# Moving layer-norm passes and values from VectorE and GpSimd to ScalarE, and bias additions into TensorE, in an attention and expert kernel

## The chip, the cores and the metric

One core of a Trainium2 chip runs the kernel. The metric is device microseconds of one execution; lower is better. The time before is the median of three runs. One more execution was taken with the hardware profiler; its rows are read here.

## What is computed

The input is 4096 tokens of 64 channels (64 rows of 64 tokens). Two blocks follow each other, both with a residual; biases are not zero.

```
xh  = (x - mean) / sqrt(var + 1e-6)                 # over the 64 channels
qkv = xh @ w_in.T + b_in                            # 4 heads of 16
s   = q @ k.T / 4, |i - j| <= 16 inside a row       # banded softmax
t   = x + softmax(s) @ v @ w_out.T + b_out
th  = (t - mean) / sqrt(var + 1e-5)
h   = th @ W_gat                                    # graph attention over 262144 edges
scores = layernorm(aggregate of h over edges)       # top 2 of 4 experts, softmax
out = t + sum over e of gate[e] * (gelu(th @ W1[e] + b1[e]) @ W2[e] + b2[e])
```

The edges have to be sorted by destination before the graph attention. Only the sort of the edge keys, the banded attention, `th`, `h` and a part of the experts run in the stage that the change touches.

## The kernel before, in words

The 32 tiles of 128 tokens go through the attention stage in 8 pairs of two units (`PAIR_T` = 4 tiles; turned, a pair is 128 partitions by 256 columns). Each engine has its own program, written out in order; engines meet through semaphores. On TensorE and ScalarE the first and last pair are written out and the middle ones are a loop over two pairs; VectorE's eight pairs are all written out.

One pair `i`, in the order of the work: TensorE turns the normalised tokens `xh` (`tokens`, L826), ScalarE copies them to SBUF (`tokens`, L651), TensorE makes queries, keys and values (`projections`, L834), ScalarE adds the biases of queries and keys (`queries_keys`, L656). TensorE makes scores with the band added (L857, L862); VectorE takes the maximum and subtracts it (L1256, L1257) for each of two halves `c`; ScalarE takes the exponential (L669); TensorE turns the result (L875), ScalarE copies it (L672), TensorE multiplies it with the values `vb` (L883); VectorE divides by the sum (L1266, L1269); TensorE turns that (L894), ScalarE copies it (L676), TensorE multiplies by `wout` (L899). VectorE adds this to the residual (L1279, called y here) and computes the second normalisation: mean (L1280, L1281), centred tokens (L1282), squares (L1283), their sum (L1284); GpSimd makes `(var + eps) ** -0.5` (L576, L577, on 4 elements a partition); VectorE multiplies (L1287); TensorE turns the tokens (L917) and ScalarE copies them (L686, L687). The router product `h` (L849) and the expert layers of the pair before (L790, gelu L632, L801, copy L637) stand between these on TensorE and ScalarE.

GpSimd prepares each pair: `xh` from the first statistics (L568, L569) and `t_sb` = x + b_out (L570). VectorE adds the value bias in `values` (L1237). The bias `b2` of the second expert layer enters as a matmul (L796) of ones with three bf16 parts of it, which VectorE makes in `bias_parts` (L1070).

VectorE's other work is a filler, `beside_attention` (L1175): the statistics of the later tokens, the bias parts, the edge keys, and then the local steps of a bitonic sort (`exchange`, L1126, instructions on L1141 and L1142). It is a generator that yields its cost in units; `sort_on` (L1186), called ten times a pair, runs it until a share of all `work` proportional to the count of calls is spent. So the place and the share of the filler in VectorE's program are set by these calls. After the eighth pair, VectorE counts the keys (L1298 and on), and the merge of the sort begins with all other stages (node records, gathers, graph attention, output) behind it.

Of the kernel before, what the change touches and what calls it, by code (L numbers as in the profile page):

```python
# [28 lines left out]
P = 128  # L29
# [49 lines left out]
PARTS = 96  # L79
NROW = 208  # L80
# [24 lines left out]
def build(nc, x, edges, w_in_t, w_out_t, w_gat, w1, w2, b2row, cols, rows, ident, band, iota, out):  # L105
    with ExitStack() as ctx:
# [20 lines left out]
        b2_sb = sb("b2_sb", [PARTS, EXPERTS * C])  # L127
        b2_part = [sb(f"b2_part_{k}", [PARTS, EXPERTS * C], BF16) for k in range(3)]
        b2_rows = sb("b2_rows", [PARTS, 2, PAIR_T, 2 * C], BF16)
# [46 lines left out]
        xh, o_sb, cen, sq, th = (sb(n, [P, PAIR_T, C]) for n in ("xh", "o_sb", "cen", "sq", "th"))  # L176
        tT_late = sb("tT_late", [P, PAIRS // 2, UTOK])
        mu2, var2, rs2 = (sb(n, [P, PAIR_T]) for n in ("mu2", "var2", "rs2"))
# [88 lines left out]
        xb_ready, parts_ready = sem("xb_ready"), sem("parts_ready")  # L267
# [274 lines left out]
        def _(pool):  # L542
# [19 lines left out]
            lp = Chain(pool, pool_attn)  # L562
            lv = Chain(pool, pool_var2)

            def normalized(i):
                lp.turn(i, 1)
                ts = bass.ds(i * PAIR_T, PAIR_T)
                lp(nc.gpsimd.tensor_tensor(xh[:, :, :], x_sb[:, ts, :], bcast(st_m[:, ts], 2, C), ALU.subtract))  # L568
                nc.gpsimd.tensor_tensor(xh[:, :, :], xh[:, :, :], bcast(rs1[:, ts], 2, C), ALU.mult).then_inc(xh_ready, 1)  # L569
                nc.gpsimd.tensor_tensor(t_sb[:, ts, :], x_sb[:, ts, :], bcast(row[:, ROW_BO:ROW_BO + C], 1, PAIR_T),  # L570
                                        ALU.add).then_inc(xb_ready, 1)

            def second_rs(i):
                lv.turn(i, 1)
# [5 lines left out]
            pool.wait_ge(s_const, 16 * NCONST)  # L580
            normalized(0)
            first_rs(1)
            with pool.Fori(0, PAIRS - 1) as i:
                turn_wait(pool, xT_ps, i + 1)
                normalized(i + 1)
                second_rs(i)
            second_rs(PAIRS - 1)
# [35 lines left out]
        def _(act):  # L623
# [26 lines left out]

            def tokens(i):  # L651
# [12 lines left out]

            def pair(i, odd, m, k, more):

                for c in range(2):
# [21 lines left out]
            act.sem_inc(ffy_sb, 1)  # L689
            tokens(0)  # L690
            queries_keys(0)
            pair(0, 0, None, None, True)
# [3 lines left out]
            pair(PAIRS - 1, 1, PAIRS // 2 - 1, 0, False)  # L696

# [75 lines left out]
        def _(pe):  # L773
# [19 lines left out]
            def second_layer(n, e):  # L793

                if e % 2 == 0:
                    nc.tensor.matmul(psZ.rearrange("p i e c -> p (i e c)"), ones_b[:, :],  # L796
                                     b2_rows[:, e // 2].rearrange("p i c -> p (i c)"), start=True, stop=False,
                                     skip_group_check=True)
# [940 lines left out]
```

## Time and profile before

| | us |
|---|---|
| median of 3 runs (577.62 to 582.91) | 582.87 |
| the profiled execution, its time | 580.88 |
| its span, first to last instruction | 579.0 |
| VectorE busy in the span | 455.6 (79%) |
| TensorE busy (weight loads apart) | 339.0 (59%) |
| GpSimd busy | 184.2 (32%) |
| ScalarE busy | 160.5 (28%) |

Times in rows are microseconds from the span's start unless marked ns. PE is TensorE's matmul side, PEld its weight loads, DVE is VectorE, ACT ScalarE, POOL GpSimd, SP SyncE. A group's row has line, engine, operation, output and input with their shapes, the count, then busy time and the mean of one in ns, then the idle time of the engine just before and what ended most of it. L1279 is line 1279 of the kernel before. Ends of matmuls are modelled. A row of the timeline may merge several instructions (x4), and neighbours on one engine can overlap a little.

### The profile page before, as it was taken

Reading aid. Unit: us, or ns where it says so; the run is one execution under the profiler, and the core shown is the slowest. Engines: PE = TensorE matmul, PEld = TensorE weight load, DVE = VectorE, ACT = ScalarE, POOL = GpSimd, SP = SyncE. Lnnn points to the kernel's source line nnn. Section 1 sums busy time; section 2 is a strip of 40 time slices with the busy share of each in tenths; the row PEclk is TensorE's granted clock in tenths of the full one; section 3 lists DMA queues with packets and bytes.
Section 4 is the critical chain, followed back from the end, with each engine's and each line's share of the span. In section 5 each row is a group of like instructions: output and inputs, shape, how many; then the busy total and the mean of one; then the engine's idle time right before and its main releaser. Section 6 shows DMA issues by size and latency. Waiting matters only on the chain.

```text
span 579.0 us, 7355 instructions
## 1 busy us (share of the span) xinstructions
PE 339.0 (59%) x2501; PEld 261.3 (45%) x2502; DVE 455.6 (79%) x1153; ACT 160.5 (28%) x241; POOL 184.2 (32%) x203
## 2 busy tenths in 40 slices
PE   2566867675667655686357867597667647615000
PEld 1334544444444434464235555487566646604000
DVE  2889799898899898877787668988895865673596
ACT  2233433333333333122122206044422413400000
POOL 3060302020202000200000177777777777710300
PEclk9999999565655575555555556575777567566555
DMA  8100000000000000030000110000101001100012
GB/s 223 67 1 1 1 1 1 0 1 0 0 0 1 0 0 1 1 23 10 1 1 0 31 12 9 9 9 9 9 9 10 8 8 10 11 3 2 1 25 49
DMA packets 21471, 8.04 MB, mean 14 GB/s; under 512 B 17493, under 2 KB 21045, under 8 KB 21173
## 3 DMA queue, kind: packets, MB, share of 16 engines
q1 hardware_dynamic: 17077, 6.13, 4.8%
q0 software_dynamic: 4352, 1.40, 2.9%
q8 instruction: 21, 0.34, 0.3%
q14 instruction: 21, 0.17, 0.1%
HBM read 5.75 MB, written 1.77 MB: 13 GB/s over the span
## 4 chain that ended last, share of the span: by engine, by line
DVE 42%; POOL 23%; PE 14%; issue 12%; ACT 5%; DMA 1%; SPq 1%; DVEq 1%; POOLq 0%; ACTq 0%
POOL room L604 21%; DVE room L1141 9%; DVE room L1142 8%; PE ps L993 2%; PE ps L801 2%; PE ps L957 2%; PE ps L899 2%; DVE y_all L391 2%; ACT L632 2%; PE ps L790 1%; DVE dense L1257 1%; PE ps L875 1%; DVE vb L1237 1%; DVE mx_a L1256 1%; POOL n1a L618 1%
## 5 line engine op out<-in xcount | busy, mean ns | idle before, releaser
L604 POOL DMA_INDIRECT room<-node_records,idx x136 | 137.7, 1012 | 133.3 <-DMA idx<-sorted_src 92.2
L1141 DVE TENSOR_TENSOR room<-room 128x128 f32<-128x128 f32 (+3 forms) x223 | 88.7, 398 | 5.4
L1142 DVE TENSOR_TENSOR room<-room 128x128 f32<-128x128 f32 (+3 forms) x223 | 88.0, 394 | 0.0
L801 PEld LDWEIGHTS ps<-w_sb,hh 128*128 128x128 f32 x256 | 58.6, 326 | 7.3 <-issue 5.2
L576 POOL TENSOR_SCALAR var<-var 128x4 f32<-128x4 f32 x8 | 4.5, 557 | 173.0 <-DVE var L1284 172.9
L801 PE MATMUL ps<-w_sb,hh 128*128 128x64 f32 x256 | 59.3, 413 | 0.0
L993 PE MATMUL ps<-room,dense 128*128 128x144 f32 x272 | 51.6, 362 | 11.5 <-DVE room L1518 11.5
L993 PEld LDWEIGHTS ps<-room,dense 128*128 128x128 f32 x272 | 48.5, 256 | 12.2 <-DVE room L1518 12.2
L875 PE MATMUL ps<-idn,dense 128*128 128x128 f32 x64 | 16.5, 409 | 44.5 <-ACT dense L669 44.5
L875 PEld LDWEIGHTS ps<-idn,dense 128*128 128x128 f32 x64 | 10.9, 207 | 51.5 <-issue 51.5
L735 ACT CAST dense<-room 128x2176 f32<-128x2176 bf16 x8 | 33.5, 4186 | 0.0
L1224 DVE TENSOR_TENSOR ohs_lo_a<-room,iota_b 128x1024 bf16<-128x1024 bf16 x29 | 20.0, 689 | 16.2 <-PE ps L783 10.5
L977 PE MATMUL ps<-idn_b,room 128*128 128x128 bf16 x136 | 15.5, 302 | 29.4 <-DVE room L1445 28.1
L632 ACT ACTIVATE hh<-ps,col 128x512 f32<-128x512 f32 x32 | 22.0, 689 | 24.6 <-PE ps L790 24.6
L977 PEld LDWEIGHTS ps<-idn_b,room 128*128 128x128 bf16 x136 | 13.6, 161 | 30.2 <-DVE room L1445 28.6
L669 ACT ACTIVATE dense<-dense 128x512 f32<-128x512 f32 x16 | 10.1, 630 | 60.9 <-DVE dense L1257 60.9
L957 PE MATMUL ps<-idn,room 128*128 128x128 f32 x28 | 9.6, 448 | 26.5 <-DVEq L1369 15.2
L783 PE MATMUL ps<-ohs_hi_a,ohs_lo_a 128*128 128x32 bf16 x232 | 19.9, 241 | 7.1 <-DVE ohs_hi_a L1225 7.0
L739 ACT ACTIVATE w_exp<-w_gap 128x48 f32<-128x48 f32 x8 | 1.9, 243 | 79.6 <-DVE w_gap L1536 79.6
L783 PEld LDWEIGHTS ps<-ohs_hi_a,ohs_lo_a 128*128 128x128 bf16 x232 | 17.7, 163 | 10.7 <-DVE ohs_hi_a L1225 10.5
L1518 DVE TENSOR_TENSOR room<-ps,msg 128x2448 f32<-128x2448 f32 x8 | 21.7, 2707 | 0.3
L790 PE MATMUL ps<-dense,w_sb 64*128 64x256 f32 x64 | 17.5, 637 | 7.1 <-ACT hh L632 7.1
(292 smaller groups left out, 722.4 us busy)
## 6 DMA issues: line engine op xcount, KB each, us to landing
room<-node_records,idx POOLq DMA_INDIRECT x136, 2.4
room<-edges SPq DMA_DIRECT2D x2, 1024.0 KB, 7.9
x_sb<-x SPq DMA_DIRECT2D x1, 896.0 KB, 6.4
out<-t_sb SPq DMA_DIRECT2D x2, 352.0 KB, 3.2
node_records<-tab SPq DMA_DIRECT2D x1, 320.0 KB, 7.7
out<-t_sb SPq DMA_DIRECT2D x1, 320.0 KB, 2.9
w_sb<-w SPq DMA_DIRECT2D x1, 256.0 KB, 2.9
win<-w_in_t SPq DMA_DIRECT2D x1, 192.0 KB, 2.4
```

Source lines behind the costliest of these rows:

```text
L604: pool.indirect_dma_start(rec_all[:, g * CH + c, :], None, node_dram, bass.IndirectOffsetOnAxis(idx[:, g, c:c + 1], 0)).then_inc(rec_in[g] ...
L632: nc.scalar.activation(hh[:, e % 2, :, :], psF, ACT.Gelu, bias=col[:, COL_B1 + e:COL_B1 + e + 1]).then_inc(ff_sb, 1)
L735: nc.scalar.copy(oh_lo[g % 2], oh_b[:, :, 0:CH].rearrange("p n c -> p c n")).then_inc(oh_cast, 1)
L783: mm = nc.tensor.matmul(psC, ohs_lo[h][:, :, c], ohs_hi[h][:, :, c], start=False, stop=False, skip_group_check=True)
L790: nc.tensor.matmul(psF[:, c, :], w1_sb[rows_, e * FF:(e + 1) * FF], tokens_[rows_], start=True, stop=True).then_inc(ff_ps, 1)
L801: mm = nc.tensor.matmul(psZ[:, 2 * t + c, e % 2, :], hh[:, e % 2, c, t * P:(t + 1) * P], w2_sb[:, e * C:(e + 1) * C], start=False, stop=Tr ...
L875: tr = nc.tensor.transpose(psE[c][:, a, :], ev[:, a, :], idn[:, :])
L977: tr = nc.tensor.transpose(psX[k][:, c - c0, :], oh_b[:, :, c], idn_b[:, :])
L993: mm = nc.tensor.matmul(psD, oh_lo[g % 2][:, c, :], rhs2[:, c, :, :].rearrange("p a b -> p (a b)"), start=c == 0, stop=c == CH - 1, skip_g ...
L1141: v.tensor_tensor(olo, lo, hi, first).then_inc(sort_step, 1)
L1142: v.tensor_tensor(ohi, lo, hi, second).then_inc(sort_step, 1)
L1518: v.tensor_tensor(rhs2, bcast(psHot, 3, MSG), bcast(msg[:, :, :], 2, WIN), ALU.mult).then_inc(rhs2_done, 1)
```

## The change

The normalised tokens of both layer norms are made by ScalarE, as `scale * x + bias` with one activation for each of the pair's four tiles, scale the inverse deviation and bias minus mean times it (`nmr1`, `nmr2`, made by GpSimd). ScalarE also squares the centred tokens with a sum along the row (`squares`) and copies the values (`values`). TensorE adds `b_in` of the values, and `b_out`, as matmuls of ones with bf16 parts, as it did for `b2`; all three lie in one tensor `parts` of 448 columns, made ahead of the first pair, and TensorE's first instruction waits for it. On TensorE the scores of pair i+1 stand at the end of pair i, ahead of the turned tokens of pair i; the router product and first layer stand behind the transposes of the exponentials; the projections of the next pair wait for `y_read`, the addition y, where they waited for the variance. VectorE's filler runs 7 units ahead of the first pair, then at three places a pair up to 0.27, 0.5 and 1.0 of the pair's share.

```diff
-            def normalized(i):
-                lp(nc.gpsimd.tensor_tensor(xh[:, :, :], x_sb[:, ts, :], bcast(st_m[:, ts], 2, C), ALU.subtract))
-                nc.gpsimd.tensor_tensor(xh[:, :, :], xh[:, :, :], bcast(rs1[:, ts], 2, C), ALU.mult).then_inc(xh_ready, 1)
-                nc.gpsimd.tensor_tensor(t_sb[:, ts, :], x_sb[:, ts, :], bcast(row[:, ROW_BO:ROW_BO + C], 1, PAIR_T),
-                                        ALU.add).then_inc(xb_ready, 1)
...
-                nc.gpsimd.tensor_tensor(rs2[:, :], var2[:, :], neghalf[:, 0:PAIR_T], ALU.pow).then_inc(rs2_done, 1)
+                lv(nc.gpsimd.tensor_tensor(rs2[:, :], var2[:, :], neghalf[:, 0:PAIR_T], ALU.pow))
+                nc.gpsimd.tensor_tensor(nmr2[:, :], mu2[:, :], rs2[:, :], ALU.mult).then_inc(rs2_done, 1)
...
+            def normalized(i):
+                for t in range(PAIR_T):
+                    at = bass.ds(i * PAIR_T + t, 1)
+                    x_ = nc.scalar.activation(xh[:, t, :], x_sb[:, at, :].rearrange("p a c -> p (a c)"), ACT.Identity,
+                                              bias=nmr1[:, at], scale=rs1[:, at])
+                x_.then_inc(xh_ready, 1)
+            def values(i):
+                act.wait_ge(v_ps, i + 1)
+                for odd in range(2):
+                    ph = slice(odd * ROW_F, (odd + 1) * ROW_F)
+                    vv = nc.scalar.copy(vb[ph].rearrange("p r c a d -> p r (c a) d")[:, :, :, odd * HD:(odd + 1) * HD],
+                                        psV[ph].rearrange("p r (a d) -> p r a d", d=HD))
+                vv.then_inc(v_sb, 1)
+            def squares(i):
+                turn_wait(act, mu2_done, i + 1)
+                for t in range(PAIR_T):
+                    at = bass.ds(i * PAIR_T + t, 1)
+                    q = nc.scalar.activation(sq[:, t, :], t_sb[:, at, :].rearrange("p a c -> p (a c)"), ACT.Square,
+                                             bias=mu2[:, t:t + 1], accum_out=var2[:, t:t + 1])
+                q.then_inc(var2_done, 1)
+            def normalized_again(i):
+                turn_wait(act, rs2_done, i + 1)
+                for t in range(PAIR_T):
+                    at = bass.ds(i * PAIR_T + t, 1)
+                    h = nc.scalar.activation(th[:, t, :], t_sb[:, at, :].rearrange("p a c -> p (a c)"), ACT.Identity,
+                                             bias=nmr2[:, t:t + 1], scale=rs2[:, t:t + 1])
+                h.then_inc(th_done, 1)
             def pair(i, odd, m, k, more):
+                if k is not None:
+                    turned_tokens(i - 1, 1 - odd, None if odd else m)
                 for c in range(2):
                     act.wait_ge(sc_cen, 2 * i + c + 1)
                     nc.scalar.activation(es[c], s1[c], ACT.Exp, scale=HD ** -0.5).then_inc(e_sb, 1)
...
                     gelu(2 * i - 2, 2 * k)
+                if more:
+                    if k is None:
+                        act.wait_ge(rs1_done, 2)
+                    normalized(i + 1)
                 act.wait_ge(oT_ps, i + 1)
                 nc.scalar.copy(oT, psOT).then_inc(oT_sb, 1)
                 if k is not None:
                     gelu(2 * i - 1, 2 * k + 1)
                 if more:
                     tokens(i + 1)
+                squares(i)
+                if more:
                     queries_keys(i + 1)
+                normalized_again(i)
                 if k is not None:
                     experts_out(i - 1, 2 * m, k)
-                act.wait_ge(tT_ps, i + 1)
-                if odd:
-                    nc.scalar.copy(tT_late[:, bass.ds(m, 1), :].rearrange("p a n -> p (a n)"), psTT)
-                nc.scalar.copy(tT[odd], psTT).then_inc(tT_sb, 1)
+                if more:
+                    values(i + 1)
...
+                for odd in range(2):
+                    here = parts[:, PART_BV + odd * 4 * HD:PART_BV + (odd + 1) * 4 * HD]
+                    nc.tensor.matmul(psV[odd * ROW_F:(odd + 1) * ROW_F], ones_b[:, 0:ROW_F], bcast(here, 1, UROWS),
+                                     start=True, stop=False, skip_group_check=True)
...
             def pair(i, odd, k, more):
                 if k is not None:
-                    router_features(i - 1, 1 - odd)
-                    first_layer(tT[0], 2 * k)
+                    turned_tokens(i - 1)
...
+                if k is not None:
+                    router_features(i - 1, 1 - odd)
+                    first_layer(tT[0], 2 * k)
                 turn_wait(pe, v_sb, i + 1)
...
                 turn_wait(pe, oT_sb, i + 1)
+                nc.tensor.matmul(psY, ones_b[:, :], bcast(parts[:, PART_BO:PART_BO + C], 1, PAIR_T), start=True, stop=False,
+                                 skip_group_check=True)
...
                 if more:
                     tokens(i + 1)
+                    turn_wait(pe, y_read, i + 1)
+                    projections(i + 1)
                 if k is not None:
                     turn_wait(pe, ff_sb, 2 * i)
-                    if more:
-                        turn_wait(pe, var2_done, i + 1)
-                        projections(i + 1)
                     second_layer(2 * i - 1, 2 * k + 1)
...
+                if more:
+                    scores(i + 1)
+            pe.wait_ge(parts_ready, 1)
             tokens(0)
             projections(0)
...
-            slots, spent, slot = 10 * PAIRS, 0, 0
-            work = 13 + 8 + 44 + 4 * len(BLOCKWISE) + 4 + 2 * len(KEPT)
+            spent = 0
+            work = 13 + 44 + 4 * len(BLOCKWISE) + 4 + 2 * len(KEPT)
+            BEFORE, SHARES = 7, (0.27, 0.5, 1.0)
+            def fill(i, part):
+                fill_to(BEFORE + (work - BEFORE) * (i + SHARES[part]) / PAIRS)
...
+            bias_parts()
             at(v.tensor_copy(idn_b[:, :], idn[:, :]))
             at(v.tensor_copy(band_b[:, :], band_sb[:, :]))
-            at(v.memset(ones_b[:, :], 1.0))
-            dve.sem_inc(band_ready, 1)
-            values(0)
+            dve.sem_inc(parts_ready, 1)
+            fill_to(BEFORE)
             for i in range(PAIRS):
-                sort_on()
                 for c in range(2):
...
+                fill(i, 0)
...
+                fill(i, 1)
                 ts = slice(i * PAIR_T, (i + 1) * PAIR_T)
-                dve.wait_ge(xb_ready, i + 1)
                 dve.wait_ge(y_ps, i + 1)
-                at(v.tensor_tensor(t_sb[:, ts, :], psY, t_sb[:, ts, :], ALU.add))
+                at(v.tensor_tensor(t_sb[:, ts, :], psY, x_sb[:, ts, :], ALU.add))
+                dve.sem_inc(y_read, 1)
                 at(v.reduce_sum(mu2[:, :], t_sb[:, ts, :], AX))
-                at(v.tensor_scalar(mu2[:, :], mu2[:, :], 1.0 / C, None, ALU.mult))
-                at(v.tensor_tensor(cen[:, :, :], t_sb[:, ts, :], bcast(mu2[:, :], 2, C), ALU.subtract))
-                at(v.tensor_tensor(sq[:, :, :], cen[:, :, :], cen[:, :, :], ALU.mult))
-                v.reduce_sum(var2[:, :], sq[:, :, :], AX).then_inc(var2_done, 1)
...
-                v.tensor_tensor(th[:, :, :], cen[:, :, :], bcast(rs2[:, :], 2, C), ALU.mult).then_inc(th_done, 1)
...
-                if i + 1 < PAIRS:
-                    values(i + 1)
+                v.tensor_scalar(mu2[:, :], mu2[:, :], -1.0 / C, None, ALU.mult).then_inc(mu2_done, 1)
+                fill(i, 2)
```

## Rows read from the trace of the kernel before

**Rows 1.** Windows: stretch, length, busy PE, PEld, DVE, ACT, POOL; clock, DMA share, GB/s.
```profile
62.00:90.00 28.00, 19.80 (x117) 13.79 (x117) 25.42 (x37) 10.40 (x18) 5.22 (x5) 1.00 0.00 1
...
175.00:205.00 30.00, 19.80 (x117) 13.79 (x117) 26.97 (x73) 10.35 (x18) 3.33 (x5) 0.50 0.00 0
```

**Rows 2.** Source line L1279, the additions y of all eight pairs.
```profile
L1279 DVE TENSOR_TENSOR t_sb<-ps,t_sb x8: 423/425/425, 31.1 to 232.2; 128x256 f32<-128x256 f32 x8
```

**Rows 3.** VectorE groups, 11 to 242 us: line, form, count | busy, mean | idle before.
```profile
L1237 DVE TENSOR_TENSOR vb<-ps,row 64x256 f32<-64x256 f32 x16 | 6.7, 422 | 5.8 <-PE ps L841 5.6
...
L1287 DVE TENSOR_TENSOR th<-cen,rs 128x256 f32<-128x256 f32 x8 | 5.3, 666 | 4.3 <-POOL rs L577 4.2
L1282 DVE TENSOR_TENSOR cen<-t_sb,mu 128x256 f32<-128x256 f32 x8 | 3.4, 425 | 0.3
```

**Rows 4.** ScalarE groups, 11 to 242 us, same columns.
```profile
L661 ACT ACTIVATE dense<-ps,bkm,col 128x256 f32<-128x256 f32 x32 | 15.4, 568 | 0.0
...
L669 ACT ACT_TABLE_LOAD x7 | 9.0, 1283 | 0.1
...
L654 ACT COPY dense<-ps 128x256 f32<-128x256 f32 x7 | 2.6, 373 | 13.0 <-PE ps L830 13.0
```

**Rows 5.** Timeline of one pair, 196 to 213 us: start, length, engine, line [idle].
```profile
196.71 1.23 PE L790 MATMUL ps<-dense,w_sb 64*128 64x256 f32 x4 [0.89 <-ACT hh L632]
...
197.50 0.41 DVE L1141 TENSOR_TENSOR room<-room 128x256 f32<-128x256 f32 x1
...
198.96 0.43 DVE L1141 TENSOR_TENSOR room<-room 128x256 f32<-128x256 f32 x1
...
201.06 1.19 PE L899 MATMUL ps<-wout,dense 128*128 128x128 f32 x4 [0.55 <-ACT dense L676]
...
202.04 0.63 PE L830 MATMUL ps<-idn,xh 128*128 128x128 f32 x2
202.38 0.42 DVE L1279 TENSOR_TENSOR t_sb<-ps,t_sb 128x256 f32<-128x256 f32 x1 [2.00 <-PE ps L899]
...
205.13 1.19 PE L837 MATMUL ps<-dense,win 128*128 128x256 f32 x2 [2.46 <-DVE var L1284]
...
207.59 1.93 ACT L661 ACTIVATE dense<-ps,bkm,col 128x256 f32<-128x256 f32 x4
...
208.16 1.24 PE L801 MATMUL ps<-w_sb,hh 128*128 128x64 f32 x8
...
210.18 1.09 PE L862 MATMUL ps<-dense 64*64 64x256 f32 x16
...
211.20 0.63 PE L849 MATMUL ps<-wgat,dense 128*128 128x32 f32 x4
...
211.76 0.70 PE L790 MATMUL ps<-dense,w_sb 64*128 64x256 f32 x4
```

**Rows 6.** Timeline of the next pair's first half, 220 to 224 us.
```profile
220.48 0.69 DVE L1256 TENSOR_REDUCE mx_b<-ps 128x8 f32<-128x512 f32 x1
...
221.93 0.63 ACT L669 ACTIVATE dense<-dense 128x512 f32<-128x512 f32 x1 [3.63 <-DVE dense L1257]
...
223.72 1.95 PE L883 MATMUL ps<-vb,dense 128*64 128x34 f32 x32
```

**Rows 7.** Timeline of the start, 8 to 29 us.
```profile
8.27 0.23 DVE L1247 CAST idn_b<-idn 128x128 bf16<-128x128 f32 x1 [3.29 <-DMA iota_sb<-iota]
...
9.91 0.66 PE L830 MATMUL ps<-idn,xh 128*128 128x128 f32 x2 [9.91 <-POOL xh L569]
...
18.66 0.69 DVE L1256 TENSOR_REDUCE mx_a<-ps 128x8 f32<-128x512 f32 x1 [1.27 <-PE ps L862]
...
23.37 2.02 DVE L1065 TENSOR_TENSOR t_sb<-t_sb 128x1792 f32<-128x1792 f32 x1
...
27.83 4.81 POOL L560 TENSOR_TENSOR rs<-st_v,neghalf 128x28 f32<-128x28 f32 x1
...
28.37 0.28 DVE L1073 CAST b_part<-b_sb 96x256 bf16<-96x256 f32 x1
```

More of the change, by code:

```diff
@@ L79 @@
 PARTS = 96
+PART_B2, PART_BV, PART_BO, NPART = 0, 256, 384, 448
 NROW = 208
@@ L126, in build @@
         w2_sb = sb("w2_sb", [FF, EXPERTS * C])
-        b2_sb = sb("b2_sb", [PARTS, EXPERTS * C])
-        b2_part = [sb(f"b2_part_{k}", [PARTS, EXPERTS * C], BF16) for k in range(3)]
-        b2_rows = sb("b2_rows", [PARTS, 2, PAIR_T, 2 * C], BF16)
+        b2_sb = sb("b2_sb", [PARTS, NPART])
+        b2_part = [sb(f"b2_part_{k}", [PARTS, NPART], BF16) for k in range(3)]
+        parts = sb("parts", [PARTS, NPART], BF16)
         ones_b = sb("ones_b", [PARTS, P], BF16)
@@ L851, in router_features, with scores @@
                 mm.then_inc(h_ps, 1)
-            def pair(i, odd, k, more):
+            def scores(i):
                 turn_wait(pe, qk_sb, i + 1)
@@ L867, in pair, with turned_tokens @@
                             mm.then_inc(sc_ps[c], 1)
+            def turned_tokens(i):
+                turn_wait(pe, h_sb, i + 1)
+                turn_wait(pe, th_done, i + 1)
+                for t in range(UNIT):
+                    tr = nc.tensor.transpose(psTT[:, t * P:(t + 1) * P], th[:, 2 * t:2 * t + 2, :].rearrange("p t c -> p (t c)"),
+                                             idn[:, :])
+                tr.then_inc(tT_ps, 1)
+            def pair(i, odd, k, more):
                 if k is not None:
-                    router_features(i - 1, 1 - odd)
-                    first_layer(tT[0], 2 * k)
+                    turned_tokens(i - 1)
                 for c in range(2):
@@ L903, in pair @@
                     tokens(i + 1)
+                    turn_wait(pe, y_read, i + 1)
+                    projections(i + 1)
                 if k is not None:
                     turn_wait(pe, ff_sb, 2 * i)
[L906 to L908 removed]
                     second_layer(2 * i - 1, 2 * k + 1)
[L910 to L919 removed]
+                if more:
+                    scores(i + 1)
+            pe.wait_ge(parts_ready, 1)
             tokens(0)
             projections(0)
[L923 removed]
+            scores(0)
             pair(0, 0, None, True)
[L925 removed]
             with pe.Fori(0, PAIRS // 2 - 1) as m:
@@ L1060, in token_stats @@
                 step(v.reduce_sum(mean, tok, AX))
-                step(v.tensor_scalar(mean, mean, 1.0 / C, None, ALU.mult))
+                step(v.tensor_scalar(mean, mean, -1.0 / C, None, ALU.mult))
                 yield 4
-                step(v.tensor_tensor(cen1, tok, bcast(mean, 2, C), ALU.subtract))
+                step(v.tensor_tensor(cen1, tok, bcast(mean, 2, C), ALU.add))
                 yield 3
@@ L1228, in _ @@
             at = Chain(dve, dve_attn)
-            dve.wait_ge(vb_zero, 1)
             dve.wait_ge(s_const, 16 * NCONST)
-            def values(i):
-                dve.wait_ge(v_ps, i + 1)
-                for odd in range(2):
-                    ph = slice(odd * ROW_F, (odd + 1) * ROW_F)
-                    vv = v.tensor_tensor(
-                        vb[ph].rearrange("p r c a d -> p r (c a) d")[:, :, :, odd * HD:(odd + 1) * HD],
-                        psV[ph].rearrange("p r (a d) -> p r a d", d=HD),
-                        bcast(row[ph, ROW_BV:ROW_BV + 4 * HD].rearrange("p (a d) -> p a d", d=HD), 1, UROWS), ALU.add)
-                vv.then_inc(v_sb, 1)
+            dve.sem_inc(h_sb, 1)
             def features(i):
```

89 lines of the change are left out of this document (34 added, 55 removed).

## The prediction

> **What bounds the kernel now.** I read the page first (busy shares, then the chain that ended last), then the table of stretches, the groups by line of VectorE and ScalarE, and last the timeline of one pair. What a reader is to see: the change lies wholly in the first 243 of 579 us, where eight pairs of units go through attention while VectorE also sorts. There VectorE is busy 25.42 of 28 us and 26.97 of 30, ScalarE only 10.4 [rows 1]. Eight additions of the attention output (L1279, "y" below) mark the pairs: first at 31.1, last at 232.2, so a pair takes 201.1/7 = 28.73 us [rows 2]. VectorE is the engine to relieve, so long as the chain through TensorE and ScalarE inside a pair is shorter than VectorE's own work. In both stretches TensorE's 117 matmuls took the same 19.80 us, once with the clock granted at 1.00 (the 2.4 GHz level), once at 0.50 (the 1.2 GHz level) [rows 1]; so I give the clock no term of its own (ends of matmuls are modelled; a limit on this).
>
> **The change, part by part.**
>
> *Off VectorE.* Centring, squaring and summing the variance are three groups of 8 instructions of about 425 ns (one stands) = 1.28 us a pair; the normalised tokens 0.67; the values 2 x 0.42 = 0.84 [rows 3]. Together 2.8 us of work a pair. With it go two kinds of waits: 4.3 us in all for GpSimd's variances, and 5.8 for TensorE's values, of which most stands once at the start [rows 3]; some 0.6 us a pair.
>
> *Filler.* The sort's units were 211 over 80 places; now 7 come before the first pair and 204 over 24 places, so 25.5 a pair instead of 26.4. One exchange of 2 units takes 1.46 us (197.50 to 198.96) [rows 5], so 0.65 us a pair goes to the start in the late pairs, about 0.5 in the early ones.
>
> *VectorE's own sum.* Early pairs: 25.4 - 2.8 - 0.5 = 22.1 us; late pairs: 27.0 - 2.8 - 0.65 = 23.5. To this come the waits that stay. The wait for y was 2.00 us in the pair shown [rows 5]. In the new order the second filler is 0.23 x 25.5 = 5.9 units, 4.3 us; it follows the scaling of the attention output, while TensorE goes on with the first layer (196.71) to the output product (201.06) and y (202.38), 5.7 us [rows 5]; so about 1.3 us of waiting stays, and I add 0.4 for the attention products. Early 23.8, late 25.2; over seven periods (four early, three late) a mean of 24.4.
>
> *The chain, which must not be longer.* From the first maximum of a pair: 1.45 us to the first exponential, 1.35 more to the second, 1.8 through its transposes (221.93 to 223.72) [rows 6], then the router product and first layer, now behind the transposes, 1.26 (211.20 to 212.46) and a switch of about 0.4, then 1.95 for the attention products, 4.35 from the first layer to the output product, a bias product, and 1.32 to y [rows 5, 6]. That is 14.1 to 14.9 us with the bias at 0.25 and ScalarE's lateness at 0 to 0.6. From y on, projections no longer wait for the variance (2.75 us after y now), but for the token transposes (202.04, 0.63) and their copy (0.37) [rows 4, 5]: 0.9 us after y. Then 3.03 us to the second layer, 0.5 for two value biases, 3.11 to the end of the scores (208.16 to 211.27, in which 0.4 of the token transposes no longer stand) [rows 5]: 7.1 to 9 us, the upper end where the matmuls take their longer durations. The chain is 21.2 to 23.9 us. So VectorE still sets the period, with little to spare; I take 24.3 us. What is late next is y, and behind it the scores.
>
> *What ScalarE takes on.* No row shows a 64-wide activation with pointers for scale and bias. The 256-wide one takes 568 ns [rows 4], four of them 1.93 us in the queue, 0.45 apart [rows 5]: the upper end. A 256-wide copy takes 373 ns and a 512-wide exponential 0.63 us, thus about 1 ns a column [rows 4, 6]; 192 columns fewer leave 0.38, or 0.26 apart, four in 1.15 us. The lower end is nothing, where the queue was idle anyway. I take 1.15 for each set of four, also for the squares with their sum; then 2 x 0.37 for the values: 4.2 us a pair (0 to 6.2). ScalarE goes from 10.4 to 14.6 us of 24, and most of it is covered: the next tokens are made while TensorE is at the first and second layer, the squares while it does the projections, the second normalisation behind queries and keys (over 1.93 us after them, longer than GpSimd's power), the values while the scores run. Uncovered are the token copies ahead of the exponentials: scores end, transposes 0.5, one or two copies 0.4 to 0.75, a table load of 1.28 [rows 4], against 1.45 of VectorE's first half: 0.7 to 1.1 late for the first exponential, at most 0.6 for the second. Without that cover each set would cost 1.15 us a pair, 8 to 9 us in all.
>
> The Trainium skill, "ScalarE: Activation LUTs", section "Rules for kernel authors", says that additions and multiplications belong on VectorE and not on ScalarE, as VectorE is the faster. In the same page, "What ACT_TABLE_LOAD costs", each pointer operand adds some 93 ns to an activation; an estimate from that page is 0.43 us for 64 columns with two pointers, 0.33 apart, so that the three sets would take 3.8 us instead of 3.45. The rows agree on the extra of a pointer (568 against 373 ns for two) [rows 4]; the sum stays the same, as these lie beside other work. The rule itself is one of the rivals below.
>
> *TensorE.* Three bias products a pair, bf16: at least nothing (they can stand in an existing wait), at most 0.6 us each, half of the two query products' 1.19 us [rows 5]. I take 0.25 each and have them in the chain.
>
> *GpSimd* loses three passes a pair and gains one of 4 elements: nothing on the path in a steady pair.
>
> *The start.* The split of the biases now runs ahead of everything on VectorE, and TensorE's first transposes wait for it. From 8.27 [rows 7]: three casts of 448 columns at 0.4 (256 columns: 0.28 [rows 7]), two differences at 0.74 (256 columns: 425 ns [rows 3]), memsets, three one-row copies and two casts for about 2.1: 4.8 us (3.5 to 6). TensorE begins at 13.1 instead of 9.91, and the first maximum at 21.9 instead of 18.66 [rows 7]. In the first pair ScalarE's next tokens wait for the variances of all later tokens and stand ahead of the copy that the output product needs: two max/difference halves 2.75, two passes of 2.02, GpSimd's power 4.81 with 0.8 around it [rows 7], four activations 1.15, copy 0.4, y 1.7: first y 15.7 us after the first maximum, at 37.6 instead of 31.1: 6.5 us lost. (The lower bound of this loss is 2, if all of this hides.)
>
> *The sum.* 6.5 lost, 7 x (28.73 - 24.3) = 31.0 gained, and behind the last y some 1 us gained (the removed passes less one more exchange): 25.5 us. The profiled execution took 580.88 us with a span of 579.0; the median of the runs is 582.87, 0.3% above it. 580.88 - 25.5 = 555.4, I say **555**. All that follows the sort is unchanged and moves forward whole.
>
> **Rivals.**
>
> *A smaller gain.* Chain and filler meet badly: the filler goes out in units of 1.5 to 2.5 us, so waits for the attention products and y add a microsecond or so each. At a period of 26.2 us: 7 x 2.5 - 5.5 = 12 us, 569. For it: y is awaited already. Against: three of the waits of before are gone.
>
> *A larger gain.* VectorE nearly without waits, 22.1 and 23.5 as above plus 0.3: mean 23.0, 7 x 5.7 - 5.5 = 34.5 us, 546. For it: the projections come 1.9 us sooner after y, and a shorter start is possible.
>
> *No change.* The freed 2.8 us turn into waits, as the chain is longer than I read it: at a period of 27.9 us the 5.5 us at the start and end are just paid: 581. Against: nothing in the rows reaches 24 us by itself.
>
> *Slower: ScalarE's queue becomes the chain.* It is in order, and the places of its new work are next to what the chain needs. Upper ends in a row: chain 23.9; the next tokens not hidden ahead of the output copy 1.8; squares at 0.45 apart, 0.7 more; two further table loads for the squares, 2 x 1.28 [rows 4]; exponentials 0.6 late: 29.6 us a period, 7 x 0.9 + 5.5 = 12 us more, 593. It decides from 27.9 us a period on. Against: ScalarE's busy time would be 10.4 + 6.2 + 2.6 = 19 us, still below the period, so it must all fall in order on the path. The rule of the page named above would tell for this rival; the trace speaks against it as far as VectorE is the busy engine, and no run here shows it yet.
>
> **How the numbers follow.** Forecast (549 to 562) 0.55; smaller gain (562 to 577) 0.21; larger (below 549) 0.12; no change 0.07; slower 0.05. A measurement of this kernel tells about 1% (5.8 us) from no change; its runs lie 0.9% apart. Faster by over 1% therefore 0.88, within 1% 0.07, slower 0.05. The range 544 to 570 takes in the start's bounds (2 to 8 us), the period from 23.0 to 26.2, and leaves out the no-change and slower cases and the end of the smaller gain, near 0.2.
>
> **What would show it.** Right: y 24 to 25 us apart, first y at 36 to 39; VectorE's waits in the pairs mostly on y; L1237, L1282 to L1284 and L1287 gone; the four-activation sets at 1 to 1.5 us; no more than two table loads a pair; sort's end some 25 us sooner. Wrong: y over 26 us apart with VectorE waiting for scores or exponentials' products, a table load ahead of the squares, or a late TensorE start beyond 14 us.

## The result, and the profile after

The changed kernel takes 554.05 us (median of 4 runs, 552.26 to 555.65) against 581.16 of the kernel before (4 runs); the ratio is 0.9546, 95% interval 0.9521 to 0.9571. Faster by 4.5%; 555 was forecast. The profiled execution has a span of 553.7 us against 579.0, 25.3 less; the medians lie 27.1 apart. One run in the experiments below, 563.19 us of the late projections, was slow by over 1.5% and is left out of its median and ratio.

The stretch from the first to the last addition y, first in the kernel before, then in the changed one (the columns are those of [rows 1]):

```profile
31.13:232.24 201.11, 131.49 (x814) 91.70 (x814) 181.09 (x378) 70.82 (x121) 28.55 (x36) 0.71 0.00 0
```

```profile
38.50:205.50 167.00, 131.73 (x835) 93.28 (x833) 151.02 (x324) 102.87 (x243) 16.34 (x21) 0.64 0.00 0
```

Seven periods of a pair: VectorE's busy time falls from 181.1 to 151.0 us (25.87 to 21.57 a pair), ScalarE's rises from 70.8 to 102.9 (10.1 to 14.7), and what VectorE idles falls from 20.0 to 16.0. TensorE is as busy as before, with 21 more matmuls. In the whole span VectorE's busy time falls by 25.0 us, from 455.6 to 430.6. The line of the additions, which answers to [rows 2]:

```profile
L1318 DVE TENSOR_TENSOR t_sb<-ps,x_sb x8: 424/425/425, 38.5 to 205.5; 128x256 f32<-128x256 f32 x8
```

So the period is (205.46 - 38.52)/7 = 23.85 us, where it was 28.73. The account of the span: the first y is 7.4 us later, the seven periods give 7 x 4.88 = 34.2 back, the stretch from the last y to the count of the keys 0.8 (10.41 to 9.58), and what lies behind took 338.7 us where it took 336.35 before, 2.3 more: -7.4 + 34.2 + 0.8 - 2.3 = 25.3.

VectorE's waits in the changed kernel from 12 to 216 us, in total, times, longest (who waits, on whom):

```profile
DVE t_sb L1318 <- PE ps L964: 9.0, 6, 3.6
DVE mx_a L1300 <- PE ps L911: 5.1, 3, 4.6
DVE sm_a L1307 <- PE ps L946: 3.8, 4, 1.9
DVE sm_b L1307 <- PE ps L946: 1.3, 5, 0.3
DVE tab L1290 <- PE ps L898: 0.7, 2, 0.4
```

Against [rows 3], the waits for GpSimd's variances and for the values are gone. What is left is the wait for y, one long wait for the first scores (4.6), and new small ones for the attention products. ScalarE's new groups (after [rows 4]; L645 and L686 the normalised tokens, L677 the squares, L668 the values):

```profile
L686 ACT ACTIVATE th<-t_sb,nmr,rs 128x64 f32 x24 | 8.6, 442 | 0.9 <-POOL nmr L572 0.9
L645 ACT ACTIVATE xh<-x_sb,nmr,rs 128x64 f32 x24 | 8.5, 428 | 0.0
L677 ACT ACTIVATE sq<-t_sb,mu 128x64 f32 x24 | 8.1, 336 | 4.2 <-DVE mu L1321 4.2
L668 ACT COPY vb<-ps 64x256 f32<-64x256 f32 x16 | 6.0, 373 | 0.1
L677 ACT ACTIVATION_READ_ACCUMULATOR sq<-t_sb,mu 128x1 f32 x32 | 6.0, 187 | 0.0
L703 ACT ACT_TABLE_LOAD x4 | 5.1, 1283 | 0.1
L695 ACT ACT_TABLE_LOAD x3 | 3.8, 1283 | 0.1
```

The loads for the exponential are still 7 in all (4 + 3), and none stands on the line of the squares (L677), so these ask for no table of their own. Each sum along a row adds a second instruction of 187 ns that reads the accumulator; it overlaps with the next square, as the timeline of a late pair shows (start, length; the columns of [rows 5]):

```profile
156.28 0.42 DVE L1318 TENSOR_TENSOR t_sb<-ps,x_sb 128x256 f32<-128x256 f32 x1
...
157.06 1.19 PE L881 MATMUL ps<-dense,win 128*128 128x256 f32 x2 [0.55 <-ACT dense L652]
...
157.69 0.35 ACT L677 ACTIVATE sq<-t_sb,mu 128x64 f32 x1 [0.78 <-DVE mu L1321]
...
157.95 0.19 ACT L677 ACTIVATION_READ_ACCUMULATOR sq<-t_sb,mu 128x1 f32 x1
158.04 0.33 ACT L677 ACTIVATE sq<-t_sb,mu 128x64 f32 x1
...
159.15 0.48 ACT L657 ACTIVATE dense<-ps,col 128x256 f32<-128x256 f32 x1
...
161.32 1.43 ACT L686 ACTIVATE th<-t_sb,nmr,rs 128x64 f32 x4
...
162.01 1.06 PE L906 MATMUL ps<-band_b,idn_b 128*128 128x512 bf16 x2
...
163.00 1.99 PE L911 MATMUL ps<-dense 64*64 64x256 f32 x16
...
166.16 0.69 DVE L1300 TENSOR_REDUCE mx_a<-ps 128x8 f32<-128x512 f32 x1
166.40 1.28 ACT L703 ACT_TABLE_LOAD   x1
```

The projections (L881) start 0.78 us after y, where it was 2.75 [rows 5]. The four squares end just when queries are there (L657 at 159.15). The scores end at 164.99, 8.7 us after y, and VectorE comes to them at 166.16, when its filler is done: in this pair VectorE is late for the scores, not the chain.

The start (after [rows 7]):

```profile
8.42 0.39 DVE L1130 CAST b_part<-b_sb 96x448 bf16<-96x448 f32 x1 [3.38 <-DMA iota_sb<-iota]
...
13.24 0.66 PE L874 MATMUL ps<-idn,xh 128*128 128x128 f32 x2 [13.24 <-DVEq L1295]
...
22.04 0.69 DVE L1300 TENSOR_REDUCE mx_a<-ps 128x8 f32<-128x512 f32 x1 [4.62 <-PE ps L911]
...
28.85 1.26 POOL L561 TENSOR_SCALAR st_v<-st_v 128x28 f32<-128x28 f32 x1 [22.14 <-DVE st_v L1124]
...
30.19 4.80 POOL L562 TENSOR_TENSOR rs<-st_v,neghalf 128x28 f32<-128x28 f32 x1
...
35.35 1.43 ACT L645 ACTIVATE xh<-x_sb,nmr,rs 128x64 f32<-128x64 f32 x4 [8.06 <-POOL nmr L563]
36.69 0.35 ACT L714 COPY dense<-ps 128x256 f32<-128x256 f32 x1
...
38.52 0.42 DVE L1318 TENSOR_TENSOR t_sb<-ps,x_sb 128x256 f32<-128x256 f32 x1 [3.64 <-PE ps L964]
```

The split of the biases holds the first transposes until 13.24 (9.91 before). Then ScalarE stands 8.06 us before the tokens of the second pair, waiting for the power on 28 elements, and the copy that the first output product needs (L714) is queued behind them.

### The profile page after: what moved, and what is told of

The parts are those of the page before. It is cut to its first block, busy times and chain, and to the rows that moved or that the text cites. A ratio compares the mean times of both kernels' runs of the same rounds, so it can differ in the third digit from the quotient of the medians.

```text
span 553.7 us, 7547 instructions
## 1 busy us (share of the span) xinstructions
PE 338.7 (61%) x2525; PEld 262.5 (47%) x2526; DVE 430.6 (78%) x1102; ACT 199.0 (36%) x385; POOL 174.7 (32%) x189
## 4 chain that ended last, share of the span: by engine, by line
DVE 35%; POOL 26%; PE 21%; issue 10%; ACT 4%; DMA 1%; SPq 1%; DVEq 0%; POOLq 0%; ACTq 0%
POOL room L594 22%; DVE room L1195 10%; DVE room L1196 8%; PE ps L834 4%; PE ps L845 3%; PE ps L1050 3%; PE ps L946 2%; PE ps L1014 2%; DVE y_all L393 2%; DVE dense L1301 2%; PE ps L935 1%; POOL n1a L608 1%; DVE room L1548 1%; PE ps L964 1%; PE ps L898 1%
## 5 line engine op out<-in xcount | busy, mean ns | idle before, releaser
L594 POOL DMA_INDIRECT room<-node_records,idx x136 | 139.1, 1023 | 133.0 <-DMA idx<-sorted_src 91.9
L1195 DVE TENSOR_TENSOR room<-room 128x128 f32<-128x128 f32 (+3 forms) x223 | 88.0, 395 | 5.8
L1196 DVE TENSOR_TENSOR room<-room 128x128 f32<-128x128 f32 (+3 forms) x223 | 86.9, 390 | 0.0
L1050 PE MATMUL ps<-room,dense 128*128 128x144 f32 x272 | 50.0, 355 | 11.6 <-DVE room L1548 11.6
L1050 PEld LDWEIGHTS ps<-room,dense 128*128 128x128 f32 x272 | 47.1, 250 | 12.2 <-DVE room L1548 12.2
L779 ACT CAST dense<-room 128x2176 f32<-128x2176 bf16 x8 | 33.6, 4206 | 0.0
L1014 PE MATMUL ps<-idn,room 128*128 128x128 f32 x28 | 9.6, 446 | 25.3 <-DVEq L1399 15.2
L775 ACT COPY dense<-ps 128x768 bf16<-128x768 bf16 (+1 forms) x24 | 16.8, 771 | 13.8 <-PE ps L1034 13.8
L834 PE MATMUL ps<-tT_late,w_sb 64*128 64x256 f32 x64 | 19.6, 711 | 2.7 <-ACT y_all L627 2.7
```

The source lines that it names most:

```text
L594: pool.indirect_dma_start(rec_all[:, g * CH + c, :], None, node_dram, bass.IndirectOffsetOnAxis(idx[:, g, c:c + 1], 0)).then_inc(rec_in[g] ...
L779: nc.scalar.copy(oh_lo[g % 2], oh_b[:, :, 0:CH].rearrange("p n c -> p c n")).then_inc(oh_cast, 1)
L834: nc.tensor.matmul(psF[:, c, :], w1_sb[rows_, e * FF:(e + 1) * FF], tokens_[rows_], start=True, stop=True).then_inc(ff_ps, 1)
L1050: mm = nc.tensor.matmul(psD, oh_lo[g % 2][:, c, :], rhs2[:, c, :, :].rearrange("p a b -> p (a b)"), start=c == 0, stop=c == CH - 1, skip_g ...
L1195: v.tensor_tensor(olo, lo, hi, first).then_inc(sort_step, 1)
L1196: v.tensor_tensor(ohi, lo, hi, second).then_inc(sort_step, 1)
```

## The experiments

Where the text says "the new kernel", it is the changed one with its 554.05 us and ratio 0.9546 (0.9521 to 0.9571). All ratios are to the kernel before, measured beside it. Differences in microseconds are between medians; the ratios give them within about 1 us.

**The chain alone.** All of VectorE's filler ahead of the first pair, in the new kernel and in the kernel before.

```diff
-            BEFORE, SHARES = 7, (0.27, 0.5, 1.0)
+            BEFORE, SHARES = work, (0.27, 0.5, 1.0)
```

> The new kernel with VectorE's whole filler ahead of the first pair; nothing is left out. The pairs then run with no filler, so the spacing of the additions y is the chain alone. My theory (VectorE's own work, filler included, sets the period of 23.85 us): spacing 21 to 23 us, shorter than now, and VectorE idle for over half of each pair. Rival (the chain through TensorE and ScalarE already sets it): spacing stays 23.5 to 24 us. The whole time grows by the filler, some 120 to 130 us, in either case.

```diff
-                while spent * slots < slot * work:
+                while spent < work:
```

> The kernel before with its whole filler ahead of the first pair; nothing is left out. My theory (the old period of 28.73 us was VectorE's work and waits, not the order on TensorE): spacing of y 22 to 24.5 us, so that the old chain is no more than 2 us longer than the new one. Rival (the new order on TensorE is what shortened the pair): spacing 26 to 28.7 us.

One timed execution each: 664.85 and 686.48 us. The additions y, in the new order and then in the old one:

```profile
L1318 DVE TENSOR_TENSOR t_sb<-ps,x_sb x8: 424/425/425, 164.7 to 315.3; 128x256 f32<-128x256 f32 x8
```

```profile
L1279 DVE TENSOR_TENSOR t_sb<-ps,t_sb x8: 424/425/426, 172.7 to 339.9; 128x256 f32<-128x256 f32 x8
```

The chain alone takes 150.6/7 = 21.5 us a pair in the new order and 167.2/7 = 23.9 in the old. Both spacings lie where my theory had them, though 2.4 us between them is more than the 2 that I had allowed, and the whole time grew by 111 and 107 us, the first less than the 120 to 130 expected. But TensorE's matmuls were not equally long in the two runs, as single periods show: two of the new order, then one of the old (the columns of [rows 1]).

```profile
185.49:209.04 23.55, 19.58 (x122) 14.05 (x120) 5.04 (x14) 15.02 (x36) 1.40 (x3) 0.50 0.00 1
273.43:294.41 20.98, 16.82 (x122) 12.26 (x120) 5.04 (x15) 15.00 (x36) 1.40 (x3) 0.66 0.00 0
```

```profile
220.06:244.12 24.06, 19.82 (x119) 13.81 (x117) 7.89 (x21) 10.11 (x17) 3.09 (x5) 1.00 0.00 1
```

In the new order the period without filler is 2.6 us longer where the same 122 matmuls take 2.8 us more: nearly all of their time is in the chain. The granted clock doesn't order these durations: the longest stand at 1.00 (the 2.4 GHz level) and at 0.50 (the 1.2 GHz level), the shorter ones at a mean of 0.66. At like matmuls the new chain is thus shorter than the old one by some 0.5 us (23.55 against 24.06), not by 2.4; ends of matmuls are modelled, which limits this. For the old kernel the answer is clear all the same: its period of 28.73 us stands 4.8 us above its chain. For the new kernel it isn't. Its matmuls took 131.7 us in the seven periods where the run without filler had 121.5, so an estimate of its chain, if all of that lies in it, is 21.5 + 10.2/7 = 23.0 us. That is above VectorE's work (21.57) and 0.9 below the period, so by this estimate VectorE alone does not set the period of the new kernel. Without filler the late exponential of the prediction can be seen in the new kernel:

```profile
235.76 1.09 PE L911 MATMUL ps<-dense 64*64 64x256 f32 x16
...
238.22 1.28 ACT L703 ACT_TABLE_LOAD   x1
239.51 1.15 ACT L703 ACTIVATE dense<-dense 128x512 f32<-128x512 f32 x2
```

The scores end at 236.85; the exponential comes 2.66 us later, behind the token copies and the table load, where VectorE's half needs 1.45 [rows 6]: 1.2 late. In the new kernel itself the exponentials wait for VectorE again (13.2 us in 11 waits on L1301, 12 to 216 us), so there this lateness is mostly covered.

**Work on VectorE and on ScalarE.** First the values back on VectorE, then the squares a second time on ScalarE.

```diff
-                if more:
-                    values(i + 1)
...
+                    vv = v.tensor_copy(vb[ph].rearrange("p r c a d -> p r (c a) d")[:, :, :, odd * HD:(odd + 1) * HD],
+                                       psV[ph].rearrange("p r (a d) -> p r a d", d=HD))
+                vv.then_inc(v_sb, 1)
...
+                if i + 1 < PAIRS:
+                    fill_to(BEFORE + (work - BEFORE) * (i + 0.8) / PAIRS)
+                    values(i + 1)
                 fill(i, 2)
```

> The new kernel with only the two copies of the values back on VectorE (0.42 us each, 0.84 a pair), at 0.8 of the pair's filler. My theory (VectorE sets the period): 5 to 8 us slower than the new kernel, so 559 to 562. Rival (the chain sets it, VectorE has room): within 1.5 us of the new kernel's 554.

```diff
                 for t in range(PAIR_T):
                     at = bass.ds(i * PAIR_T + t, 1)
+                    nc.scalar.activation(sq_more[:, t, :], t_sb[:, at, :].rearrange("p a c -> p (a c)"), ACT.Square,
+                                         bias=mu2[:, t:t + 1], accum_out=spare[:, t:t + 1])
```

> The new kernel with a second set of four squares with their sums on ScalarE, into a scratch tile, ahead of queries and keys: 1.35 us more a pair at the tightest place of ScalarE's queue. My theory (ScalarE's additions are covered by VectorE's filler): 0 to 4 us slower than the new kernel. Rival (ScalarE's queue is the chain): 8 x 1.35 = 10 to 11 us slower, 564 to 565.

Between first and last y, values on VectorE and then squares twice:

```profile
38.50:211.30 172.80, 132.30 (x835) 93.91 (x833) 156.77 (x338) 98.44 (x229) 17.23 (x21) 0.63 0.00 0
```

```profile
38.40:208.40 170.00, 130.66 (x834) 93.72 (x833) 151.30 (x323) 111.19 (x299) 15.86 (x21) 0.60 0.00 1
```

The values on VectorE: 559.48 us, ratio 0.9641 (0.9610 to 0.9672), 5.4 us slower than the new kernel. VectorE's busy time grew by 5.75 us, and the seven periods by 5.8 (with matmuls 0.6 us longer in all): nearly every microsecond put on VectorE is a microsecond of time. The squares twice: 557.08 us, ratio 0.9605 (0.9576 to 0.9635), 3 us slower. ScalarE's busy time grew by 8.3 us, the seven periods by 3.0, about a third of it (with matmuls 1.1 us shorter). Both times lie in the ranges of my theory, and ScalarE's queue is not what the period is made of; but it is not free either. That work on VectorE counts in full although the chain is as long may be because VectorE's filler stands between steps of the chain; no run here separates that.

**The filler's places alone**, in the kernel before.

```diff
-                while spent * slots < slot * work:
+                pair, place = divmod(slot - 1, 10)
+                goal = 7 + (work - 7) * (pair + {3: 0.27, 5: 0.5, 9: 1.0}.get(place, 0)) / PAIRS
+                while spent < goal:
```

> The kernel before with only the filler's places changed: 7 units ahead of the first pair's scores, then 0.27 of a pair's share after both halves of the scores, 0.5 after the attention output, the rest behind the values. My theory (the removed work and waits make the gain): 0 to 8 us faster than before, since the waits for y, values and scores hardly shrink at the old work of 25.9 us a pair. Rival (the places of the filler make it): 15 us or more faster.

583.61 us, ratio 1.0072 (1.0047 to 1.0096): slower by 0.7%. The rival is out, and my expectation of a small gain missed too. VectorE's waits, 12 to 250 us:

```profile
DVE vb L1239 <- PE ps L841: 13.4, 8, 5.0
DVE th L1289 <- POOL rs L577: 12.2, 8, 1.5
DVE t_sb L1281 <- PE ps L899: 2.5, 3, 1.7
```

The waits for y fall from 10.5 to 2.5 us, and those for GpSimd's variances (4.2 to 12.2) and for the values (5.6 to 13.4) take their place, as nothing of the filler stands ahead of them. Few places for the filler go with taking these two dependent steps off VectorE. (The third place stood behind the values here; another place for it was not tried.)

**The order on TensorE.** First the turned tokens put back ahead of the scores, then the projections behind the variance.

```diff
-                if k is not None:
-                    turned_tokens(i - 1)
                 for c in range(2):
...
+                turned_tokens(i)
                 if more:
                     scores(i + 1)
```

> The new kernel with only the turned tokens of a pair put back ahead of the next scores on TensorE. They wait for ScalarE's second normalisation, some 6.5 us after y, when TensorE ends the second layer at about 6. My theory: 0.5 to 1 us later scores a pair, partly covered by the filler in the late pairs: 2 to 6 us slower than the new kernel. Rival (scores ahead of the tokens carries most of the gain): 12 us or more slower.

```diff
-                    turn_wait(pe, y_read, i + 1)
+                    turn_wait(pe, var2_done, i + 1)
```

> The new kernel with only the wait ahead of the projections changed back from the addition y to the variance, which is now ScalarE's fourth square: 2.9 us after y where the projections began 0.8 us after it. My theory (chain of 21.5 us and VectorE's work of 21.6 us stand close together in the new kernel, so that 2 us more of chain show in part): 4 to 10 us slower than the new kernel. Rival (VectorE alone sets the period): 0 to 2 us slower. Rival (the chain alone): 14 us slower.

Tokens first: 561.64 us, ratio 0.9672 (0.9649 to 0.9696), 7.6 us slower, above my 2 to 6 and below the rival's 12. A period is 174.6/7 = 24.9 us, and the waits are for the scores:

```profile
DVE mx_a L1298 <- PE ps L911: 14.9, 6, 5.3
```

14.9 us against 5.1. Projections late: 558.05 us with runs from 553.89 to 559.98, ratio 0.9604 (0.9569 to 0.9639), whose interval touches that of the new kernel. It is 4.0 us slower by the medians, at the lower edge of my 4 to 10. The period is 24.4, 0.5 more. Its stretch from first to last y:

```profile
38.40:209.00 170.60, 121.77 (x834) 87.07 (x833) 150.49 (x323) 102.51 (x243) 16.32 (x21) 0.72 0.00 0
```

In this profile nearly the same matmuls took TensorE 121.8 us, with a mean granted clock of 0.72, where the new kernel had 131.7 at 0.64. So the 2.4 us by which the projections start later (3.15 us after y) can be partly given back by shorter matmuls, and this run doesn't settle what that wait costs at equal matmuls.

**The start.** The statistics of the later tokens ahead of the first pair; the wait for the biases later; both.

```diff
-            BEFORE, SHARES = 7, (0.27, 0.5, 1.0)
+            BEFORE, SHARES = 13, (0.27, 0.5, 1.0)
```

> The new kernel with the whole statistics of the later tokens (13 units in place of 7) ahead of the first pair. VectorE idles 4.6 us there, and two passes of 2.02 us fit. GpSimd's power then starts some 7 us sooner, and ScalarE's copy for the first output product no longer waits for it. My theory of the start (6.5 us lost there by my sum, 7.4 by the trace, most of it behind this wait): first y at 33 to 35 us in place of 38.5, and 3 to 5 us faster than the new kernel. Rival (the loss is the late first transposes alone): within 1 us of the new kernel.

```diff
                 nc.tensor.matmul(psK, win[:, P:2 * P], xT, start=True, stop=True).then_inc(qk_ps, 1)
+                if isinstance(i, int) and i == 0:
+                    pe.wait_ge(parts_ready, 1)
...
-            pe.wait_ge(parts_ready, 1)
             tokens(0)
```

> The new kernel where TensorE waits for the split biases only ahead of the first value bias, not ahead of its first transposes. These then begin when ScalarE's tokens are there, near 11.2 us in place of 13.2, so the first maximum at 20 in place of 22.0, and the first y at 36.3 to 36.8 in place of 38.5, since the power that the first output copy waits for follows the first maxima. My theory (the late first transposes cost 2 to 3 us of the start by themselves): 1 to 3 us faster than the new kernel. Rival (VectorE's sum of work from 8.4 us on is what counts, and only its order changes): within 1 us.

> Both changes of the start: the later wait for the split biases and the 13 units ahead of the first pair. VectorE then ends its statistics at 21.2 us, after the scores are there (19.7), so it no longer idles there. My theory: first y at 32.5 to 33.5 against 33.6 with the 13 units alone, and 0 to 1 us faster than that kernel. Rival (the two gains add): 2 us or more faster than that kernel's 547.2.

Statistics ahead: 547.19 us, ratio 0.9439 (0.9417 to 0.9461), 6.9 us faster than the new kernel (6.2 by the ratios), more than I expected. The start in its timeline:

```profile
21.88 5.61 POOL L562 TENSOR_TENSOR rs<-st_v,neghalf 128x28 f32<-128x28 f32 x1
21.92 0.69 DVE L1300 TENSOR_REDUCE mx_a<-ps 128x8 f32<-128x512 f32 x1 [0.43 <-PE ps L911]
...
33.59 0.43 DVE L1318 TENSOR_TENSOR t_sb<-ps,x_sb 128x256 f32<-128x256 f32 x1 [0.30 <-PE ps L964]
```

The power begins at 21.9 instead of 30.2, VectorE no longer idles 4.6 us before the first maximum, and the first y comes at 33.6 (38.5). The seven periods hold 3.0 us less of VectorE's work than in the new kernel and are 1.3 us shorter, with matmuls 3.7 us shorter. Wait for the biases later: 551.16 us, ratio 0.9512 (0.9486 to 0.9538), 2.9 less than the new kernel with intervals that overlap; its power begins 3.3 us sooner and its first y comes 3.3 us sooner (35.2), the count of keys at 211.6 in place of 215.0. Both: 546.99 us, ratio 0.9443 (0.9421 to 0.9466), the same as the statistics alone, as expected: once VectorE is busy up to the first maximum, sooner scores have nobody waiting for them.

**A second share of the filler** on top of the statistics ahead.

```diff
-            BEFORE, SHARES = 13, (0.27, 0.5, 1.0)
+            BEFORE, SHARES = 13, (0.27, 0.56, 1.0)
```

> The kernel with 13 units ahead of the first pair, and the second place of the filler up to 0.56 of the pair's share in place of 0.5, so 1.5 units (1.0 to 1.2 us) a pair from the third place to the second. VectorE waits 9.4 us in all for y there and 1.2 us for scores. My theory (the 2.5 us of waits a pair that are left come from filler meeting the chain badly, and y's wait is the largest): 2 to 7 us faster than that kernel's 547.2, y's waits down to 4 us or less. Rival (chain of 21.5 us and work of 21.1 us cannot be laid closer, the wait only moves to the scores): within 1.5 us, the waits for scores up by as much as y's fall.

547.04 us, ratio 0.9435 (0.9415 to 0.9456), no change: here the rival was right and my theory wrong. Its waits:

```profile
DVE mx_a L1300 <- PE ps L911: 6.6, 5, 2.8
DVE t_sb L1318 <- PE ps L964: 3.4, 3, 2.6
```

With 0.5 these were 1.2 and 9.4: y's waits fell by 6.0, those for scores rose by 5.4. The simplest of the fastest versions is thus the new kernel with 13 units ahead of the first pair, 547.19 us; the two others, 546.99 and 547.04, don't differ from it.

## Why the prediction came out as it did

The bound was right: VectorE's work sets the time in the pairs of the kernel before, not the chain (28.73 against 23.9 us), and what is taken off VectorE comes back as time (values back: 5.75 us of work, 5.8 of time). That 555 came so near to 554.05 is in part luck, as terms of the sum were off in both directions: 3.2 us more from the period, 0.9 less from the start, 0.2 less behind the last y and 2.3 less from all that follows.

- *The period*, 24.3 forecast, 23.85 measured: 31.0 us of gain became 34.2. Of its parts the step "Filler" failed: I counted 211 units over 80 places in the kernel before, but its list of work has 8 more for the bias parts, 219, so 27.4 a pair against 25.5. 1.9 units a pair leave, not 0.9. At 0.73 us a unit (1.46 for an exchange of 2) that is 1.4 us, and with 2.8 for the passes it gives 4.2 of the 4.3 us by which VectorE's busy time a pair fell; I had 3.3 to 3.45. The filler that left the pairs is in part not saved but moved: up to the first y VectorE is busy 22.7 us where it was 17.0, and the later first y pays for some of it.
- *The waits that stay*, 1.7 us a pair forecast (1.3 for y, 0.4 for products). VectorE idled 16.0/7 = 2.3. Inside the seven periods the waits for y, products, scores and the copy to `tab` make 11.3 us of the 16.0, so 1.6 a pair; but y took only 0.8 and the products 0.7. The other 0.7 a pair are short gaps between VectorE's own instructions, for which the sum had no term. Moving filler between its places only moved the waits, as the last experiment shows.
- *The chain*, 21.2 to 23.9 forecast, 21.5 measured alone, some 23.0 by the estimate above for the matmuls of the new kernel. The step "VectorE still sets the period, with little to spare" is too strong. By that estimate the chain is longer than the 21.57 of work; ScalarE's doubled squares cost a third of their length, and the turned tokens ahead of the scores 1.1 us a pair.
- *ScalarE's price* was too low: 1.43 us for a set of four tokens where I took 1.15 from the rows, 1.44 for the squares with their sums, 0.75 for the values; 5.05 us a pair instead of 4.2. By the Trainium skill's "ScalarE: Activation LUTs", section "What ACT_TABLE_LOAD costs", an estimate was 0.43 us for one such activation and 0.33 for the spacing; the trace agrees, with 428 ns for one and 1.43 us for four, and the slope that I had drawn from two other groups was the poorer guide. The Trainium skill's "ScalarE: Activation LUTs", section "Rules for kernel authors", puts additions and multiplications on VectorE, as up to about three times faster per element in bf16. The trace, in f32, agrees in direction: 1.43 us on ScalarE against 0.43 of an undisturbed pass on VectorE. Followed here the rule would have misled, because the dearer place was the one with idle time.
- *The start*: the first transposes at 13.24 (13.1 forecast), the first maximum at 22.04 (21.9), the first y at 38.5 (37.6). 7.4 us lost for 6.5; the size missed by GpSimd's multiply-add, which I took with 0.8 for all around the power and which took 1.26 by itself beside VectorE's cast. The cause that I named, the power that the first output copy waits for, is borne out by moving it: the first y came 3.3 us sooner with the power 3.3 us sooner, and 4.9 with the power 8.3 sooner. The second kernel was 6.9 us faster, the idle time of VectorE that it filled and shorter matmuls included; these shares were not separated.
- *Behind the last y* 0.8 for 1. *"All that follows moves forward whole"* is off by 2.3 us, of which 1.2 lie between the gathers' first start (304.5 for 331.0) and the end, and 1.1 between the count of the keys and that start. Over the profiles of seven other kernels here (the last seven experiments) that part is between 334.7 and 338.4 us; I did not follow it.
- *The clock without a term* held between the kernel before and after (131.5 and 131.7 us of TensorE work), yet not among the experiments, as the late projections and the two runs without filler show. That two stretches of one trace agreed (19.80 us each) did not make it a rule.

Of the rivals, the one with ScalarE's queue as the chain is refuted by the doubled squares, that of no change by the result. The period of 23.85 us lies between the forecast and the larger gain's 23.0; the smaller gain's 26.2 did not come. Of the 4.88 us that a pair gained, 4.3 are VectorE's work (2.8 the passes, the rest mostly filler that went ahead of the first y) and 0.6 its idle time, about as much as the two waits that are gone. The shares of passes and filler rest on the groups of the traces: only the values were put back singly, and the filler's places alone, in the kernel before, gained nothing. The order on TensorE matters for the new period (7.6 us with the tokens first).

## What to carry to other kernels

Before moving work off a busy engine, measure or bound the chain without that engine's filler: the difference between period and chain is what relief can bring. Compare them at like matmul durations, as the chain moves with these. Where the two have met, further relief need not pay in full: 3.0 us less work in the pairs gave 1.3 here. A dearer engine with idle time was the right place for work here; the place in that engine's order matters, as the doubled squares ahead of the queries and keys show. What is made ahead of a loop should be ordered by who waits longest for it: here one long operation on GpSimd, started 8 us sooner, brought the first y 4.9 us forward, while another share of the filler changed nothing.

## What the runs showed of the hardware

GpSimd's small operations stretch beside VectorE's wide ones. The inverse deviation on 4 elements a partition took 1.07 us in a late pair and this in the first one of the changed kernel:

```profile
41.45 0.69 POOL L570 TENSOR_SCALAR var<-var 128x4 f32<-128x4 f32 x1 [6.14 <-ACT sq L677]
...
42.23 3.06 POOL L571 TENSOR_TENSOR rs<-var,neghalf 128x4 f32<-128x4 f32 x1
...
45.36 1.44 POOL L572 TENSOR_TENSOR nmr<-mu,rs 128x4 f32<-128x4 f32 x1
```

VectorE ran 2048-wide passes there with 2.29 us each (42.13 to 44.42 and 44.45 to 46.74), and GpSimd's last one ended at 46.80, with the second of them. ScalarE waited 3.15 us for it before the normalised tokens (46.93). The prediction put GpSimd at nothing only for a steady pair; whether this wait cost time here was not tried. In the kernel with the statistics ahead, the small multiplication of L563 on 28 elements, 0.24 us in the changed kernel, took 2.29 us (27.57 to 29.86) beside a VectorE pass that ended at 29.76. The Trainium skill, "SBUF — State Buffer", section "SBUF: two separate sides", says that the two engines share a port pair, which one holds for a whole instruction while the other blocks; for a VectorE operation with two SBUF inputs, as these passes have, that holds against a GpSimd operation that reads SBUF. The ends at 46.74 and 46.80, and at 29.76 and 29.86, agree with it; the power's end at 45.29, in the middle of VectorE's second pass, does not follow from it by itself. No run here separates it from another cause.
